# Four value buffers and a new order on the sync queue and on GpSimd in a fused attention and expert kernel

## The chip, the cores and the metric

The kernel runs on one core of a Trainium2 chip. The metric is the device time of one execution in microseconds (us). The kernel before takes 1774.02 us, the median of three runs between 1773.19 and 1776.74.

Five engines work at the same time and meet at semaphores only: TensorE (PE) multiplies matrices, VectorE (DVE), ScalarE (ACT) and GpSimd (POOL) compute on tiles, and the sync engine (SP) issues transfers. Each engine takes its instructions in the order in which they are written. A wait therefore holds everything that is written behind it on the same engine.

## The reference

32 sequences of 100 tokens (model width 512) pass one attention layer over the first 100 rows of a context, and then a feed-forward layer of a shared expert and 16 routed ones:

```python
q = (Q @ WQ.T).reshape(B, Sq, NHEAD, D_K).transpose(0, 2, 1, 3)      # 16 heads of 32
scores = jnp.einsum('bhqd,bhkd->bhqk', q, k) / jnp.sqrt(jnp.float32(D_K))
attn = jax.nn.softmax(jnp.where(causal, scores, -jnp.inf), axis=-1)
y = jnp.einsum('bhqk,bhkd->bhqd', attn, v)
x = x + (y.transpose(0, 2, 1, 3).reshape(B, Sq, D_MODEL) @ Wfc.T + bfc)
x = x + _L0_ffn_ref(_layernorm(x, axis=-1), ...)   # top-k routing, gelu(g) * u, shared expert
```

The layer norm ahead of the attention is folded into the projections and the scores.

## The kernel before

The program has two stages: `attention`, up to about 512 us, and `feed_forward`. The change touches only the first.

The attention runs in steps n = 0 to 34. The unit of a step is a batch (one sequence of 100 rows), but values, output projection and second layer norm work on tiles of 128 rows, 25 in all. Tile k belongs to a step in two ways. `v_tile(n)` is the tile whose first row lies in batch n + 1: its values are computed by TensorE at the end of step n (`values`) and copied to the buffer `vt` by ScalarE (`vt_copy`). `o_tile(n)` is the tile whose last row lies in batch n - 2: it is projected in step n, its bias is added, and it is normalised and turned in steps n and n + 1. Since 128 does not divide by 100, some steps have no such tile. A step that has an `o_tile` is called a step with a tile below.

In step n TensorE computes the score products of batch n (`scores`), turns the probabilities of batch n - 1 in four parts (`p_turn` 0 to 3), projects the tile, computes up to two parts of the next group's keys and queries (`kq`), attends batch n - 1 (`attend`, after which it raises `PV_full`) and computes `values`. VectorE takes the masked scores (`masks`), their maxima (`peaks`, whose small multiplication is line 727), and the reciprocals of the sums (`invert`). ScalarE computes the exponentials and splits tiles in a high part. GpSimd multiplies the probabilities with the reciprocals, in two halves of eight heads: `normalise(n, 0)` in step n and `normalise(n - 1, 1)` in the step after. It also adds the bias to the residual tile `xres` (`add_bias`), computes the low parts of context and x (`ctx_low`, `x_low`) and the factors of the layer norms (`rstd2` for a tile, `rstd1` for a group of four batches). `p_turn` 0 and 1 wait for `normalise(m, 0)`, 2 and 3 for `normalise(m, 1)`; `scores` of a batch wait for `yT_lo` of the batch two before.

The sync queue places a tile's values in the buffers `v` of the batches (`place_values`, line 359): two or three pieces, since a tile reaches into two or three batches. A piece for batch m waits until batch m - VB has been attended, as it takes that batch's buffer (`v[m % VB]`, VB = 3). In the same step, behind that, stand the store of the normalised tile, the loads of x, the slices of context and x, the store of `x2` (line 403, after the addition `residual` on VectorE) and the load of the next `xres` (line 352).

Of the kernel before, what the change touches and what calls it, by code (L numbers as in the profile page):

```python
# [21 lines left out]
P = 128  # L22
# [7 lines left out]
GT = GB * SQ  # L30
# [72 lines left out]
def attention(nc, t, handover):  # L103
    ctx = ExitStack()
    with ctx:
# [3 lines left out]
        def sem(name):  # L109
            return ctx.enter_context(nc.semaphore(name))  # L110

        CR, CX, YR, VB = 2 * GT, 96, 2 * P, 3
        w = {m: Halves(ctx, nc, "w" + m, [P, KC, D]) for m in "qvo"}
        w["k"] = handover.tokens
        xin = sb("xin", [P, KC, D])
# [82 lines left out]
        def has(n):  # L198
            return 0 <= n < B
# [65 lines left out]
        def last_batch(tile):  # L265

            return (P * tile + P - 1) // SQ

        def v_tile(n):

            tiles = [k for k in range(NT) if P * k // SQ == n + 1]
            return tiles[0] if tiles else None

        def o_tile(n):

            tiles = [k for k in range(NT) if last_batch(k) == n - 2]
            return tiles[0] if tiles else None
# [42 lines left out]
        @block.sync  # L320
        def _(sp):
            def load_w(m, i):
                src = t.w[m].rearrange("(k p) n -> p k n", p=P)[:, :, i * HD:(i + 1) * HD]
                sp.dma_start(stages[m, i].rearrange("p (k n) -> p k n", k=KC), src).then_inc(w_in[m, i], 16)

            def load_x(m):
                ge(sp, ln1_stats, m - GB + 1)
                sp.dma_start(xin[0:SQ, m % GB, :], t.x[ds(m * SQ, SQ), :]).then_inc(x_in[m % GB], 16)

            def load_slice(m, kind):  # L330

                if m < (GB if kind == "x" else 2 * GB) + 2:
                    sp.wait_ge(ctx_lo, 2 * GB)
                else:
                    sp.wait_ge(xT_lo if kind == "x" else ctx_lo, m - 1)
                src = (t.xT if kind == "x" else t.ctxT).rearrange("(k p) n -> p k n", p=P)
                sp.dma_start(raw(m, kind), src[:, :, ds(m * SQ, SQ)]).then_inc(raw_sem(m, kind), 16)

            def store_turned(tile):

                sp.wait_ge(x2T_lo, tile + 1)
                for side, dst in ((x2T.hi, t.x2T_hi), (x2T.lo, t.x2T_lo)):
                    sp.dma_start(dst[:, :, ds(tile * P, P)], side[:, :, out_slot(tile)].bitcast(f32))\
                        .then_inc(x2T_out[tile % 2], 16)

            def store_logits(tile):
                sp.wait_ge(lgT_done, tile + 1)
                sp.dma_start(t.logitsT[:, ds(tile * P, P)], lgT[:, tile % 2, :]).then_inc(lgT_out[tile % 2], 16)

            def load_xres(tile):  # L350
                ge(sp, x2_done, tile)
                sp.dma_start(xres[:, :], t.x[ds(tile * P, P), :]).then_inc(xres_in, 16)

            def place_values(tile):

                sp.wait_ge(vt_done, tile + 1)
                for m, r0, r1, q0, q1 in pieces_of(tile):
                    ge(sp, PV_full, m - VB + 1)
                    sp.dma_start(v[m % VB][q0:q1, :], vt[tile % 2][r0:r1, :]).then_inc(v_in[tile % 2], 16)

            load_w("k", 0)
            sp.dma_start(craw[:, :, :], t.ctxT.rearrange("(k p) n -> p k n", p=P)[:, :, 0:GT]).then_inc(craw_in, 16)
            load_w("k", 1)
            sp.dma_start(xin[:, :, :], t.w["q"].rearrange("(k p) n -> p k n", p=P)).then_inc(wq_in, 16)
            sp.dma_start(x0raw[:, :, :], t.xT.rearrange("(k p) n -> p k n", p=P)[:, :, 0:GT]).then_inc(x0raw_in, 16)
            load_w("v", 0)
            load_w("v", 1)
            load_w("o", 0)
            sp.wait_ge(w_lo["k"], 1)
            load_w("o", 1)  # L370
            sp.dma_start(mask[:, :], t.mask).then_inc(consts_in, 16)
            sp.dma_start(bias[:, :], t.bfc.partition_broadcast(P)).then_inc(consts_in, 16)
            sp.dma_start(gate_raw[:, :, :], t.gateT.rearrange("(k p) n -> p k n", p=P)).then_inc(gate_in, 16)
            sp.wait_ge(ctx_lo, GB)
            sp.dma_start(craw[:, :, :], t.ctxT.rearrange("(k p) n -> p k n", p=P)[:, :, GT:2 * GT]).then_inc(craw_in, 16)
            sp.wait_ge(wq_lo, 1)
            for m in range(GB):
                load_x(m)
            for m in (0, 1):
                load_slice(2 * GB + m, "c")  # L380
                load_slice(GB + m, "x")
            load_x(GB)
            load_xres(0)

            def step(n):
                g, b = divmod(n, GB)
                tile, turned, routed = o_tile(n), o_tile(n - 1), o_tile(n - 2)
                if v_tile(n - 1) is not None:
                    place_values(v_tile(n - 1))
                if turned is not None:  # L390
                    sp.wait_ge(xn2_done, turned + 1)
                    sp.dma_start(t.xn2[ds(turned * P, P), :], xn2[:, :]).then_inc(xn2_out, 16)
                if has(n + GB + 1):
                    load_x(n + GB + 1)
                for m in ctx_steps(n):
                    if m + 2 < B:
                        load_slice(m + 2, "c")
                for m in x_steps(n):
                    if m + 2 < B:
                        load_slice(m + 2, "x")  # L400
                if tile is not None:
                    sp.wait_ge(x2_done, tile + 1)
                    sp.dma_start(t.x2[ds(tile * P, P), :], x2[:, tile % 2, :]).then_inc(x2_out[tile % 2], 16)
                    if tile + 1 < NT:
                        load_xres(tile + 1)
                if routed is not None:
                    store_logits(routed)
                if n == GB * (NG - 2) + 2:
                    sp.wait_ge(ctx_lo, B)
                    sp.wait_ge(xT_lo, B)  # L410
                    sp.dma_start(handover.unit, t.wgu[0, :, 0, :]).then_inc(handover.unit_in, 16)
                    sp.wait_ge(B_full, full("kq", NG - 1, KC - 1))
                    for i in range(2):
                        sp.wait_ge(x2T_out[i], 32 * (N0 // P // 2))
                    for dst, src in ((handover.tokens.hi, t.x2T_hi), (handover.tokens.lo, t.x2T_lo)):
                        sp.dma_start(dst[:, :, :].bitcast(f32), src[:, :, 0:N0]).then_inc(handover.tokens_in, 16)
                if turned is not None:
                    store_turned(turned)
                if n == B + 2:
                    store_logits(o_tile(n - 1))  # L420

            for n in range(B + 3):
                step(n)
            sp.wait_ge(xn2_out, 16 * NT)
            for i in range(2):
                tiles = (NT + 1 - i) // 2
                sp.wait_ge(x2_out[i], 16 * tiles)
                sp.wait_ge(x2T_out[i], 32 * tiles)
                sp.wait_ge(lgT_out[i], 16 * tiles)

        @block.gpsimd
        def _(pool):
# [18 lines left out]
            def x_low(m):  # L451
                pool.wait_ge(xT_hi, m + 1)
                low_part(nc.gpsimd, xT.lo[:, :, tokens(m)], raw(m, "x"), xT.hi[:, :, tokens(m)]).then_inc(xT_lo, 1)
# [23 lines left out]
            def normalise(m, h):  # L477
                heads = slice(h * HH, (h + 1) * HH)
                scores = probs[0:SQ, m % 2, :].rearrange("p (h k) -> p h k", h=NH)[:, heads, :]
                pool.wait_ge(inverted, 2 * m + h + 1)  # L480
                pool.tensor_tensor(scores, scores, total[:, m % 2, heads].unsqueeze(2).broadcast_to([SQ, HH, SQ]),
                                   ALU.mult).then_inc(normed, 1)
# [19 lines left out]

            def step(n):
                tile = o_tile(n)
                if tile is not None:
                    add_bias(tile)
                if has(n - 1):
                    normalise(n - 1, 1)
                for m in ctx_steps(n):
                    ctx_low(m)  # L510
                for m in x_steps(n):
                    x_low(m)
                if tile is not None:
                    rstd2(tile)
                if has(n) and n % GB == GB - 1 and n < B - 1:
                    rstd1(n // GB + 1)
                if has(n):
                    normalise(n, 0)

            for n in range(B + 3):  # L520
                step(n)
# [1035 lines left out]
```

## Time and profile before

| | us |
|---|---|
| median of three runs | 1774.02 |
| the profiled execution | 1773.24 |
| its span, first to last instruction | 1771.6 |
| TensorE busy in the span | 1691.5 |
| VectorE, ScalarE, GpSimd busy | 856.5, 777.9, 452.4 |

Busy time is an average over two stages with different limits, so it has to be read by stretch. The granted clock is TensorE's share of its full 2.4 GHz; it has two levels, 1.00 and 0.50.

### The profile page before, as it was taken

The numbers are of one execution on the slowest core, as the hardware profiler recorded it, in microseconds if no ns is written. First come the engines' busy times: TensorE is split into PE (matmuls) and PEld (weight loads), VectorE is DVE, ScalarE is ACT, GpSimd is POOL, SyncE is SP. The second block draws the span as 40 slices with busy tenths as digits, with TensorE's granted clock in tenths as the row PEclk, the third lists the DMA queues.
The fourth block names the chain that finished last, engine by engine and source line by source line (L and its number), as shares of the span: only waits on it lengthen the run. The fifth ranks groups of instructions, "written<-read, shape, count | busy, mean of one in ns | idle before, by whom it ended". The sixth has DMA issues, their size and how long they took to land.

```text
span 1771.6 us, 29599 instructions
## 1 busy us (share of the span) xinstructions
PE 1691.5 (95%) x10896; PEld 1535.2 (87%) x10896; DVE 856.5 (48%) x1383; ACT 777.9 (44%) x2064; POOL 452.4 (26%) x516
## 2 busy tenths in 40 slices
PE   7899998999779999999999999999999999999997
PEld 6787877878658999999999999999999999999996
DVE  5676666667733332221245545445454555545441
ACT  4766666666632211111134444444444444444441
POOL 3455445444350040000011212112222220121111
PEclk9999999999979999999999999999999999999999
DMA  6354344344362242221245555445555554555521
GB/s 213 81 150 125 101 144 129 106 131 155 97 204 76 78 74 72 72 71 59 83 146 172 146 157 159 147 149 158 155 149 157 155 150 143 158 154 160 154 42 18
DMA packets 143389, 223.82 MB, mean 126 GB/s; under 512 B 40522, under 2 KB 78398, under 8 KB 143294
## 3 DMA queue, kind: packets, MB, share of 16 engines
q1 hardware_dynamic: 126494, 183.93, 33.2%
q0 software_dynamic: 16800, 38.60, 9.8%
q8 instruction: 61, 1.00, 0.2%
q14 instruction: 34, 0.28, 0.0%
HBM read 170.32 MB, written 45.60 MB: 122 GB/s over the span
## 4 chain that ended last, share of the span: by engine, by line
PE 69%; DVE 1%; ACT 1%; issue 0%; POOL 0%
PE psG L81 8%; PE psG L83 8%; PE psG L82 8%; PE psU L83 8%; PE psU L81 8%; PE psU L82 8%; PE psY L81 7%; PE psY L82 7%; PE psY L83 7%; PE psY L1272 1%; DVE h_lo L88 0%; DVE hg L1457 0%; ACT h_hi L1318 0%; ACT hg L1344 0%; POOL out L1188 0%
## 5 line engine op out<-in xcount | busy, mean ns | idle before, releaser
L1344 ACT ACTIVATE hg<-psG 128x384 f32<-128x384 f32 (+1 forms) x192 | 95.3, 496 | 599.5 <-PE psU L83 599.5
L1457 DVE TENSOR_TENSOR hg<-psU,hg 128x384 f32<-128x384 f32 (+1 forms) x192 | 108.2, 563 | 457.9 <-ACT hg L1344 457.9
L81 PE MATMUL psY<-dn_hi,h_hi 128*128 128x512 f32 x584 | 229.7, 393 | 1.8 <-DVE h_lo L88 1.8
L597 ACT ACTIVATE probs<-probs,peak 100x100 f32<-100x100 f32 x512 | 185.9, 365 | 103.5 <-DVE peak L727 103.5
L83 PE MATMUL psY<-dn_hi,h_lo 128*128 128x512 f32 x584 | 230.7, 395 | 0.0
L82 PE MATMUL psY<-dn_lo,h_hi 128*128 128x512 f32 x584 | 230.2, 394 | 0.0
L1174 POOL DMA_INDIRECT xg<-after_attention_normed,idx_gather x48 | 48.0, 1000 | 549.9 <-PE psY L1272 535.6
L88 DVE TENSOR_TENSOR gu_lo<-gu_raw,gu_hi 128x1024 fp32r<-128x1024 f32 x135 | 165.5, 1226 | 46.1 <-ACT gu_hi L1318 46.1
L88 DVE TENSOR_TENSOR h_lo<-hg,h_hi 128x384 fp32r<-128x384 f32 (+1 forms) x192 | 108.3, 564 | 121.9 <-ACT h_hi L1318 121.9
L1318 ACT ACTIVATE h_hi<-hg 128x384 fp32r<-128x384 f32 (+1 forms) x192 | 101.7, 530 | 128.4 <-DVE hg L1457 128.4
L1318 ACT ACTIVATE gu_hi<-gu_raw 128x1024 fp32r<-128x1024 f32 x135 | 141.4, 1047 | 0.7 <-DMA gu_raw<-in_wgu 0.7
L81 PE MATMUL psG<-wk_then_tokens_hi,gu_hi 128*128 128x384 f32 (+1 forms) x384 | 133.4, 347 | 5.6 <-DVE gu_lo L88 5.6
L83 PE MATMUL psG<-wk_then_tokens_hi,gu_lo 128*128 128x384 f32 (+1 forms) x384 | 131.8, 343 | 0.0
L82 PE MATMUL psG<-wk_then_tokens_lo,gu_hi 128*128 128x384 f32 (+1 forms) x384 | 131.6, 343 | 0.0
L81 PE MATMUL psG<-xT_hi,gu_hi 128*128 128x384 f32 x384 | 130.7, 340 | 0.0
L83 PE MATMUL psU<-wk_then_tokens_hi,gu_lo 128*128 128x384 f32 (+1 forms) x384 | 130.2, 339 | 0.0
L82 PE MATMUL psU<-wk_then_tokens_lo,gu_hi 128*128 128x384 f32 (+1 forms) x384 | 130.2, 339 | 0.0
L81 PE MATMUL psU<-wk_then_tokens_hi,gu_hi 128*128 128x384 f32 (+1 forms) x384 | 130.1, 339 | 0.0
L81 PEld LDWEIGHTS psY<-dn_hi,h_hi 128*128 128x128 f32 x584 | 109.8, 188 | 23.3 <-DVE h_lo L88 2.7
L83 PEld LDWEIGHTS psY<-dn_hi,h_lo 128*128 128x128 f32 x584 | 109.6, 188 | 23.4
L83 PE MATMUL psG<-xT_hi,gu_lo 128*128 128x384 f32 x384 | 129.3, 337 | 0.0
L82 PE MATMUL psG<-xT_lo,gu_hi 128*128 128x384 f32 x384 | 128.9, 336 | 0.0
(173 smaller groups left out, 3854.3 us busy)
## 6 DMA issues: line engine op xcount, KB each, us to landing
gu_raw<-in_wgu SPq DMA_DIRECT2D x135, 512.0 KB, 4.3
dn_raw<-in_wdn SPq DMA_DIRECT2D x136, 256.0 KB, 3.3
xin<-in_x SPq DMA_DIRECT2D x32, 200.0 KB
xres<-in_x SPq DMA_DIRECT2D x25, 256.0 KB, 3.6
after_attention<-x SPq DMA_DIRECT2D x25, 256.0 KB, 3.1
after_attention_normed<-xn SPq DMA_DIRECT2D x25, 256.0 KB, 2.6
normed_turned_hi<-x2T_hi SPq DMA_DIRECT2D x25, 256.0 KB, 2.7
normed_turned_lo<-x2T_lo SPq DMA_DIRECT2D x25, 256.0 KB, 2.9
```

The costliest lines, as they stand in the source:

```text
L81: nc.tensor.matmul(out, lhs.hi[li], rhs.hi[ri], start=first, stop=False)
L82: nc.tensor.matmul(out, lhs.hi[li], rhs.lo[ri], start=False, stop=False)
L83: return nc.tensor.matmul(out, lhs.lo[li], rhs.hi[ri], start=False, stop=last)
L88: return eng.tensor_tensor(lo, whole, hi.bitcast(f32), ALU.subtract)
L597: last = nc.scalar.activation(scores, scores, ACT.Exp, bias=peak[:, m % 2, h:h + 1], scale=DK ** -0.5, accum_out=total[:, m % 2, h:h + 1])
L1174: pool.indirect_dma_start(xg[:, i, :], None, t.xn2, bass.IndirectOffsetOnAxis(ap=idx_gather[:, i:i + 1], axis=0))\
L1272: last = nc.tensor.transpose(X[:, k * P:(k + 1) * P], xg[:, i, k * P:(k + 1) * P], ident[:, :])
L1318: return nc.scalar.activation(out, in_, ACT.Copy)
L1344: nc.scalar.activation(hg[:, f % 2, 0:n], G[f % 2][:, 0:n], ACT.Gelu).then_inc(gelu_done, 1)
L1457: nc.vector.tensor_tensor(hg[:, f % 2, 0:n], U[f % 2][:, 0:n], hg[:, f % 2, 0:n], ALU.mult)\
```

## The change

The number of value buffers goes from three to four. In the sync queue's step, `place_values` stands at the end of step n for `v_tile(n)`, instead of at the start of step n + 1 for the same tile; tile 0 is placed ahead of the steps. On GpSimd `normalise(n - 1, 1)` stands ahead of `add_bias`, and `normalise(n, 0)` ahead of `rstd2` and `rstd1`.

```diff
-        CR, CX, YR, VB = 2 * GT, 96, 2 * P, 3
+        CR, CX, YR, VB = 2 * GT, 96, 2 * P, 4
...
             load_xres(0)
+            place_values(0)
 
             def step(n):
                 g, b = divmod(n, GB)
                 tile, turned, routed = o_tile(n), o_tile(n - 1), o_tile(n - 2)
-                if v_tile(n - 1) is not None:
-                    place_values(v_tile(n - 1))
...
                 if turned is not None:
                     store_turned(turned)
+                if v_tile(n) is not None:
+                    place_values(v_tile(n))
...
                 tile = o_tile(n)
+                if has(n - 1):
+                    normalise(n - 1, 1)
                 if tile is not None:
                     add_bias(tile)
-                if has(n - 1):
-                    normalise(n - 1, 1)
                 for m in ctx_steps(n):
                     ctx_low(m)
                 for m in x_steps(n):
                     x_low(m)
+                if has(n):
+                    normalise(n, 0)
                 if tile is not None:
                     rstd2(tile)
                 if has(n) and n % GB == GB - 1 and n < B - 1:
                     rstd1(n // GB + 1)
-                if has(n):
-                    normalise(n, 0)
```

The sync queue at the end of step 2 and in step 3, before: the three pieces of tile 3 (from `vt` to `v`) and what stands behind them, up to the load of `xres`, with the semaphores that each instruction waits for.

```order
L359 DMA v<-vt 16x512 [waits PV_full,vt_done]
L359 DMA v<-vt 100x512 [waits PV_full]
L359 DMA v<-vt 12x512 [waits PV_full]
L328 DMA xin<-in_x 100x512 [waits ln1_stats]
L337 DMA craw<-in_ctxT 128x4x100 [waits ctx_lo]
L403 DMA after_attention<-x 128x512 [waits x2_done]
L352 DMA xres<-in_x 128x512 [waits x2_done]
```

The same place now:

```order
L359 DMA v<-vt 16x512 [waits vt_done]
L359 DMA v<-vt 100x512 [waits PV_full]
L359 DMA v<-vt 12x512 [waits PV_full]
L328 DMA xin<-in_x 100x512 [waits ln1_stats]
L337 DMA craw<-in_ctxT 128x4x100 [waits ctx_lo]
L402 DMA after_attention<-x 128x512 [waits x2_done]
L352 DMA xres<-in_x 128x512 [waits x2_done]
```

No instruction has moved. The piece of batch m waits for a count of `PV_full` of m - 3 now and of m - 2 before; for the first piece here that count has become 0 and the wait has gone.

GpSimd from the end of step 7 to the beginning of step 9, before (line 481 is `normalise`, 488 `add_bias`, 88 with `cT_lo` and `xT_lo` `ctx_low` and `x_low`, 469 to 475 `rstd2`; the first row is `normalise(7, 0)`):

```order
L481 TENSOR_TENSOR probs<-probs,total 100x800
L488 TENSOR_TENSOR xres<-xres,bias_sb 128x512
L481 TENSOR_TENSOR probs<-probs,total 100x800
L88 TENSOR_TENSOR cT_lo<-craw,cT_hi 128x4x64
L88 TENSOR_TENSOR cT_lo<-craw,cT_hi 128x4x100
L88 TENSOR_TENSOR xT_lo<-craw,xT_hi 128x4x100 x2
L469 TENSOR_SCALAR mv<-mv 128x1
L471 TENSOR_TENSOR mv<-mv,half 128x1
L472 TENSOR_SCALAR offset<-mv 128x1
L475 TENSOR_TENSOR offset<-offset,mv 128x1
L481 TENSOR_TENSOR probs<-probs,total 100x800
L488 TENSOR_TENSOR xres<-xres,bias_sb 128x512
```

The same stretch now, from `normalise(7, 1)` on (all line numbers are one higher):

```order
L482 TENSOR_TENSOR probs<-probs,total 100x800
L489 TENSOR_TENSOR xres<-xres,bias_sb 128x512
L88 TENSOR_TENSOR cT_lo<-craw,cT_hi 128x4x64
L88 TENSOR_TENSOR cT_lo<-craw,cT_hi 128x4x100
L88 TENSOR_TENSOR xT_lo<-craw,xT_hi 128x4x100 x2
L482 TENSOR_TENSOR probs<-probs,total 100x800
L470 TENSOR_SCALAR mv<-mv 128x1
L472 TENSOR_TENSOR mv<-mv,half 128x1
L473 TENSOR_SCALAR offset<-mv 128x1
L476 TENSOR_TENSOR offset<-offset,mv 128x1
L482 TENSOR_TENSOR probs<-probs,total 100x800
L489 TENSOR_TENSOR xres<-xres,bias_sb 128x512
```

`add_bias` now stands between `normalise(7, 1)` and the split of the context instead of ahead of `normalise(7, 1)`, and `normalise(8, 0)` stands ahead of the four instructions of `rstd2` instead of behind them.

## Rows read from the trace of the kernel before

**Rows 1.** The page, its first line.

```profile
span 1771.6 us, 29599 instructions
```

**Rows 2.** Busy us (and instructions) by stretch; then granted clock, DMA share, GB/s.

```profile
37.96:488.63 450.67, 405.64 (x4089) 344.06 (x4088) 303.06 (x572) 295.06 (x1270) 217.38 (x250) 0.97 0.43 124
...
512.17:1771.60 1259.43, 1244.12 (x6560) 1155.09 (x6560) 527.07 (x779) 460.16 (x756) 215.64 (x239) 0.99 0.43 124
```

**Rows 3.** TensorE's waits from 40 to 512: us in total, times, longest.

```profile
PE psA L889 <- DVE yT_lo L88: 14.4, 9, 4.1
PE psA L872 <- POOL probs L481: 13.7, 6, 4.0
...
PE psB L872 <- POOL probs L481: 6.8, 2, 5.4
```

**Rows 4.** Timeline of TensorE: start, us, instruction, [idle before, what ended it].

```profile
167.25 0.47 PE L872 MATMUL psA<-ident,probs 100*100 100x100 f32 x3 [2.13 <-POOL probs L481]
...
177.06 0.59 PE L889 MATMUL psA<-kT,qT 32*100 32x100 f32 x13
...
191.92 0.70 PE L889 MATMUL psA<-kT,qT 32*100 32x100 f32 x20
...
290.14 0.60 PE L889 MATMUL psA<-kT,qT 32*100 32x100 f32 x15 [1.45 <-DVE yT_lo L88]
...
310.74 0.70 PE L889 MATMUL psA<-kT,qT 32*100 32x100 f32 x20
```

**Rows 5.** Timeline of the sync queue in step 8; the us include the wait.

```profile
144.06 11.28 SPq L359 DMA_DIRECT2D v<-vt  x3
...
158.47 0.43 SPq L352 DMA_DIRECT2D xres<-in_x  x1
```

**Rows 6.** Timeline of VectorE: the residual addition of step 8, `yT_lo` in step 9.

```profile
150.90 0.69 DVE L748 TENSOR_TENSOR x<-psD,xres 128x512 f32<-128x512 f32 x1
...
174.74 0.57 DVE L88 TENSOR_TENSOR yT_lo<-psA,yT_hi 128x400 fp32r<-128x400 f32 x1 [2.35 <-ACT yT_hi L526]
```

**Rows 7.** Timeline of GpSimd in steps 7 to 9.

```profile
141.52 1.28 POOL L488 TENSOR_TENSOR xres<-xres,bias_sb 128x512 f32<-128x512 f32 x1
145.61 1.52 POOL L481 TENSOR_TENSOR probs<-probs,total 100x800 f32<-100x800 f32 x1 [2.81 <-DVE total L732]
...
148.79 2.05 POOL L88 TENSOR_TENSOR xT_lo<-craw,xT_hi 128x400 fp32r<-128x400 f32 x2
...
164.44 1.28 POOL L488 TENSOR_TENSOR xres<-xres,bias_sb 128x512 f32<-128x512 f32 x1 [7.79 <-DMA xres<-in_x]
```

**Rows 8.** The sync queue's own waits from 40 to 512.

```profile
SPq L359 <- PE psA L926: 53.6, 6, 9.1
```

**Rows 9.** By stretch, as rows 2: two of the half-clock stretches.

```profile
168.16:171.57 3.41, 3.41 (x34) 2.79 (x32) 1.53 (x4) 2.21 (x11) 3.04 (x6) 0.50 0.52 116
...
362.72:366.13 3.41, 3.41 (x25) 3.10 (x16) 1.62 (x5) 1.91 (x9) 2.50 (x5) 0.50 0.32 106
```

**Rows 10.** VectorE's line 727: all of it (ns min/median/max), then step 8's.

```profile
L727 DVE TENSOR_SCALAR peak<-peak x64: 170/172/2544, 42.4 to 483.7; 100x8 f32<-100x8 f32 x64
...
148.34 1.53 DVE L727 TENSOR_SCALAR peak<-peak 100x8 f32<-100x8 f32 x1
```

**Rows 11.** Timeline of VectorE and of GpSimd at the last batch.

```profile
485.99 0.20 DVE L732 RECIPROCAL total<-total 100x8 f32<-100x8 f32 x1
...
485.59 0.21 POOL L469 TENSOR_SCALAR mv<-mv 128x1 f32<-128x1 f32 x1 [6.02 <-DVE mv L755]
...
487.06 1.52 POOL L481 TENSOR_TENSOR probs<-probs,total 100x800 f32<-100x800 f32 x1
```

**Rows 12.** Timeline of GpSimd at the end of step 23, VectorE's next `masks`.

```profile
380.38 1.05 POOL L462 TENSOR_TENSOR mv<-mv,half 100x4 f32<-100x4 f32 x1
...
381.60 1.52 POOL L481 TENSOR_TENSOR probs<-probs,total 100x800 f32<-100x800 f32 x1 [0.17 <-DVE total L732]
...
386.19 1.05 DVE L714 SCALAR_TENSOR_TENSOR probs<-psA,mv,mask_sb 100x800 f32<-100x800 f32 x1 [2.68 <-PE psA L889]
```

## The prediction

> **What bounds the kernel now.** The page comes first: a span of 1771.6 us [rows 1]. The table by stretch then splits it [rows 2]. The feed-forward stage, from 512.17 on, takes 1259.4 us with TensorE busy for 1244.1, and no edit touches it. In the 450.7 us of attention steps TensorE is busy for 405.6; the 45 us that are left, and what the clock loses, are all that this change can win. The list of TensorE's waits names the parts [rows 3]: the score products waited for `yT_lo` (14.4 us, 9 times), the second pair of turns (`p_turn` 2 and 3, into psA) for GpSimd's second `normalise` (13.7 us, 6 times, the longest 4.0), the first pair for the first `normalise` (6.8 us, twice).
>
> Next I looked for those six waits in TensorE's timeline; the one of step 9 is shown, 2.13 us before 167.25 [rows 4]. They lie in steps 4, 9, 13, 18, 22 and 27. Each follows a step that opens with placing a value tile of three pieces (tiles 3, 7, 10, 14, 17, 21: those whose first row lies more than 72 rows into its batch). These preceding steps (3, 8, 12, 17, 21, 26; I call them short) run no `values`.
>
> The chain of step 9 is read backwards. In step 8 the sync queue sat on the three pieces of a value tile for 11.28 us from 144.06: the third piece needs PV_full of batch 7, which is attended late in that same step. Only at 158.47 did it issue the load of `xres` for the next tile [rows 5], although the addition that this load waits for ended at 151.59 (150.90 + 0.69) [rows 6]. `add_bias` therefore waited 7.79 us and ran from 164.44 to 165.72, and `normalise(8, 1)`, behind it on GpSimd, could not start earlier, though nothing else was missing [rows 7]. The queue lost 53.6 us in six such waits, 9.1 us at the longest [rows 8].
>
> **The change part by part.**
> Moving `place_values` from a step's start to the end of the step ahead: the printed order of the sync queue is the same row for row. Between the two places stands no other instruction, so the term is 0.
>
> Four buffers: the third piece now needs PV_full of one batch less, which is attended in the step ahead of the queue's position and before `vt_done`, on which the queue waits anyway. The six waits of 53.6 us go. What is late next on that queue is `x2_done`. In step 8 the `xres` load would go out near 152.1 (151.59 and some 0.5 for the store ahead of it). If it takes as long as now, from 158.47 to the start of `add_bias` at 164.44, it is there at 158.1, six us earlier than now, and `add_bias` stands behind a `normalise` that needs step 9's own first `masks`. So it finds its data.
>
> Second `normalise` ahead of `add_bias`: even a late `xres` can no longer hold it. Either edit alone frees the six turns, which makes this the safest term: **-13.7 us** [rows 3]. Bounds: -14 and, if half of it only moves to the next wait, -7.
>
> Clock. After three of these six waits the granted clock stood at 0.50 (1.2 instead of 2.4 GHz) for 3.41 us, from 168.16 (the wait before it ended at 167.25) and again from 362.72 in step 22 [rows 9]; the third such stretch lies in step 18. Work of 3.41 us at half speed takes 1.7 us at full speed, so 3 x 1.7 = **-5.1 us**. A fourth such stretch, early in step 9, follows a wait of the score products, which I leave in. Bounds: 0 (the drops fall elsewhere) and -6.8.
>
> A check by like steps: steps 10 and 18 hold the same TensorE instructions. From score products to the next, step 10 took 14.86 us (177.06 to 191.92) and step 18 took 20.60 (290.14 to 310.74) [rows 4]. The difference of 5.74 is the wait of 4.0 and one clock loss of 1.7, so nothing else was hiding under the wait.
>
> The price of `add_bias` in the new place. Before, it mostly ran in GpSimd's idle time ahead of the step: 141.52, with `normalise(7, 1)` only at 145.61 [rows 7]. Now it runs behind that, 147.1 to 148.4, and pushes `ctx_low` and `x_low` back by 1.28 us. VectorE's small multiplication in `peaks` is held while GpSimd works: it took 0.172 us in the median, 2.54 at the most, and 1.53 in step 8, where it came at 148.34 [rows 10], some 0.06 before the new end of `add_bias`. The price is 0.06 if it slips in there, and 1.1 if the next instruction of 1.05 us goes first (`x_low`, 2.05 for two [rows 7]). I take 1.1, since the row of step 8 shows a hold past the end of one instruction. Behind it wait the exponentials, `yT_lo` and the next score products.
> The Trainium skill (SBUF — State Buffer, section Who interferes with whom) says that a VectorE `tensor_scalar` and a GpSimd instruction take turns on a shared port pair, and that the later one blocks until the earlier has finished. The 1.53 us beside 0.172 agree that it blocks; that it lasted beyond the running instruction does not. By the page every hold would end with `add_bias`, this term would be near 0, and the sum 1.0 us lower.
>
> Who pays it: in a PE-bound step `yT_lo` ended at 175.31 (174.74 + 0.57) [rows 6] and the score products began at 177.06 [rows 4]; 1.75 us of cover hide 1.1. In the six short steps there is no cover (six of the nine waits for `yT_lo` stand there). Of these, 8, 12, 17 and 21 split context and x and are already held (1.53 in step 8), so they change by a few tenths either way; step 26 has no context left to split; step 3 pays in full. Term: **+1.0 us**. Bounds: -1 and 6 x 1.1 = +6.6.
>
> First `normalise` ahead of `rstd2` and `rstd1`: it gains only where the reciprocal is there before `rstd2` has finished and TensorE waits. That is the last batch: reciprocal done at 486.19 (485.99 + 0.20), `rstd2` from 485.59 on, `normalise` at 487.06 [rows 11], TensorE waiting 5.4 us for it [rows 3]. It can start near 486.26: **-0.8 us**. The reverse side: `rstd2` (1.5 us, 485.59 to 487.06) and `rstd1` end later. In step 23 `rstd1` ended at 381.43 (380.38 + 1.05), `normalise` ran from 381.60 and the next group's `masks` began at 386.19 [rows 12]. In the new order `normalise` (1.52), `rstd2` (1.5) and `rstd1` (1.05 and a short instruction, some 1.4) run in a row from 381.6 to about 386.0. Cover of 0.2 us: nothing is paid, but up to 1 us each in the five steps that end a group and carry a tile if the held multiplication makes the reciprocal late (bounds 0 and +5).
>
> Sum: -13.7 - 5.1 + 1.0 - 0.8 = -18.6 us, against the profiled execution's own 1773.24 us (span 1771.6 and 1.6 around it): 1754.6. The median of the three runs is 0.8 higher, 1774.02, so I write 1755.
>
> **The rivals.**
> First, the price reaches TensorE: the multiplication is held in all six short steps and `rstd1` is late at five groups' starts. For it speaks the cover of only 0.2 us; against it that four short steps pay already. -18.6 + 5.6 (6.6 for 1.0) + 5 = -8, about 1765.
> Second, the wait moves instead of going: the turns come earlier, but the score products behind them then wait for ScalarE's exponentials. Against it stands step 10, which needed 14.86 us with the same work. Half the gain, 1764.
> Third, slower: `add_bias` in mid-step holds the multiplication in every one of the 17 steps up to 23 that have a tile, and in the nine of them that also split x the second multiplication too. 17 x 1.1 + 9 x 1.05 = 28 us against 19.6 gained: 1782. It decides only if the 1.75 us of cover is used up in the PE-bound steps as well; a single hold of 1.1 doesn't do that.
> Fourth, it doesn't do what it says: the sync queue is held by something else and the turns by another input: 1773. That the move leaves the order as it was speaks for it, that two edits independently remove the same wait against it.
>
> **How the numbers follow.** Forecast 0.69 (1750 to 1760 with the clock's bounds), first rival 0.14, second 0.07, third 0.04, fourth 0.06. 0.2% is 3.5 us, about what a measurement of this kernel tells from no change: faster 0.90, same 0.06, slower 0.04. The range 1749 to 1766 holds the forecast and most of the first two rivals.
>
> **What would show it.** Sync queue: no wait on PV_full at the placing of values, and `xres` landing before the second `normalise` in steps 9, 13, 18, 22, 27. TensorE: no wait of psA turns for GpSimd; the waits of score products for `yT_lo` still near 14 us; step 18 near 14.9 us. Clock: no 0.50 stretch in steps 9 to 22 but the one that follows the score products. VectorE: the multiplication's total hold larger than now, with `add_bias` ahead of it. The forecast is wrong if the score products' waits grow by more than 6 us, or if `masks` begin to wait for `rstd1`.

## The result, and the profile after

The changed kernel takes 1766.70 us (median of 6 runs, 1765.63 to 1768.33); the kernel before, run beside it, takes 1773.61 us (6 runs, 1772.99 to 1777.51). The ratio is 0.9956, 95% interval 0.9943 to 0.9969. It is faster by 6.9 us, where 18.6 were forecast. The profiled execution took 1766.76 us.

The page's first line and the table by stretch of the changed kernel (columns as in [rows 2]; the stretches are cut at the same instructions as there):

```profile
span 1765.2 us, 29598 instructions
...
38.20:481.18 442.98, 407.75 (x4090) 346.43 (x4089) 315.98 (x572) 292.52 (x1269) 216.19 (x245) 0.97 0.44 126
505.30:1765.20 1259.90, 1244.49 (x6560) 1154.91 (x6560) 527.12 (x779) 460.09 (x756) 216.35 (x239) 0.99 0.43 124
```

The attention steps lost 7.69 us (450.67 to 442.98), the feed-forward stage grew by 0.47, and what lies ahead and in between by 0.8: the 6.4 us of the span come from the steps. The waits say of what they are made. TensorE's, from 40 to 512 (us in total, times, longest):

```profile
PE psA L890 <- DVE yT_lo L88: 18.2, 9, 4.1
...
PE psB L873 <- POOL probs L482: 6.1, 2, 4.6
```

Against [rows 3], the row of psA turns that wait for GpSimd (13.7 us, 6 times) is gone altogether. The row of score products that wait for `yT_lo` grew from 14.4 to 18.2 us, and the last batch's wait went from 5.4 to 4.6.

The sync queue's and GpSimd's waits over the same time, and the sync queue's timeline in step 8:

```profile
SPq L359 <- ACT vt L527: 83.1, 24, 7.6
...
POOL xres L489 <- DMA xres<-in_x: 0.7, 1, 0.7
...
145.03 2.32 SPq L359 DMA_DIRECT2D v<-vt  x3
...
154.26 0.43 SPq L352 DMA_DIRECT2D xres<-in_x  x1
```

The queue waits only for the values themselves (`vt`), no longer for an attended batch (53.6 us in [rows 8]). The three pieces take it 2.32 us instead of 11.28 [rows 5], and the load of `xres` goes out at 154.26 instead of 158.47; GpSimd waited for it once, 0.7 us, where it had waited 46.1 us in 10 waits. So the change does all that it says. What it costs is seen on VectorE, in the group of the small multiplication in `peaks` (busy us, mean ns | idle before), first before, then changed:

```profile
L727 DVE TENSOR_SCALAR peak<-peak 100x8 f32<-100x8 f32 x64 | 25.9, 405 | 2.2
```

```profile
L728 DVE TENSOR_SCALAR peak<-peak 100x8 f32<-100x8 f32 x64 | 39.9, 623 | 2.2
```

64 multiplications take 14.0 us more. Step 8 shows how. The timeline of GpSimd, VectorE and ScalarE in the changed kernel:

```profile
146.61 1.53 POOL L482 TENSOR_TENSOR probs<-probs,total 100x800 f32<-100x800 f32 x1 [1.37 <-DVE total L733]
148.09 1.29 POOL L489 TENSOR_TENSOR xres<-xres,bias_sb 128x512 f32<-128x512 f32 x1
149.35 1.73 POOL L88 TENSOR_TENSOR cT_lo<-craw,cT_hi 128x256 fp32r<-128x256 f32 x2
151.05 2.03 POOL L88 TENSOR_TENSOR xT_lo<-craw,xT_hi 128x400 fp32r<-128x400 f32 x2
...
149.34 2.77 DVE L728 TENSOR_SCALAR peak<-peak 100x8 f32<-100x8 f32 x1
...
152.15 0.38 ACT L598 ACTIVATE probs<-probs,peak 100x100 f32<-100x100 f32 x1 [4.86 <-DVE peak L728]
```

GpSimd works from 146.61 to 153.08 without a gap. The multiplication arrives at 149.34, while `add_bias` is in its last 0.04 us, and is done at 152.11: it is held through the rest of `add_bias`, both context splits and the first of the two x splits (a split of 1.02 us that ends near 152.07). Before, the same multiplication took 1.53 us from 148.34 [rows 10]. The exponentials begin 0.04 us after it, and `yT_lo` and the next score products come behind them. The multiplication waits for no semaphore of GpSimd, only for the reduction ahead of it on its own engine, so the engines do not meet at semaphores only.

Those score products open the next step, and each set waits for `yT_lo`. TensorE's timeline behind the short steps 3, 8, 12, 17 and 21, then the table by stretch of the five places where the clock stood at 0.50 between 60 and 437:

```profile
86.07 1.20 PE L890 MATMUL psA<-kT,qT 32*100 32x100 f32 x32 [1.75 <-DVE yT_lo L88]
159.01 1.34 PE L890 MATMUL psA<-kT,qT 32*100 32x100 f32 x24 [2.80 <-DVE yT_lo L88]
218.30 0.96 PE L890 MATMUL psA<-kT,qT 32*100 32x100 f32 x32 [2.08 <-DVE yT_lo L88]
290.47 0.77 PE L890 MATMUL psA<-kT,qT 32*100 32x100 f32 x22 [2.68 <-DVE yT_lo L88]
348.86 1.19 PE L890 MATMUL psA<-kT,qT 32*100 32x100 f32 x32 [2.21 <-DVE yT_lo L88]
...
86.64:90.05 3.41, 3.41 (x32) 2.95 (x25) 1.21 (x3) 2.13 (x6) 1.73 (x4) 0.50 0.13 48
158.32:165.14 6.82, 6.13 (x48) 5.28 (x49) 4.99 (x9) 3.40 (x12) 4.91 (x8) 0.50 0.49 148
219.76:223.17 3.41, 3.41 (x12) 2.73 (x11) 3.41 (x6) 1.31 (x3) 2.60 (x2) 0.50 0.29 89
291.44:294.85 3.41, 3.41 (x13) 2.96 (x14) 3.35 (x6) 1.05 (x2) 2.54 (x4) 0.50 0.45 130
349.46:352.88 3.42, 3.42 (x31) 2.96 (x25) 2.78 (x5) 1.35 (x4) 1.90 (x4) 0.50 0.30 95
```

The same places in the kernel before (step 17's is in [rows 4]), and its two half-clock stretches that [rows 9] does not show:

```profile
85.43 0.79 PE L889 MATMUL psA<-kT,qT 32*100 32x100 f32 x24 [1.36 <-DVE yT_lo L88]
156.78 0.87 PE L889 MATMUL psA<-kT,qT 32*100 32x100 f32 x27 [2.25 <-DVE yT_lo L88]
217.93 0.88 PE L889 MATMUL psA<-kT,qT 32*100 32x100 f32 x28 [1.31 <-DVE yT_lo L88]
351.67 0.87 PE L889 MATMUL psA<-kT,qT 32*100 32x100 f32 x27 [1.42 <-DVE yT_lo L88]
...
157.92:161.33 3.41, 3.41 (x14) 2.93 (x13) 3.41 (x6) 0.00 (x1) 0.00 (x0) 0.50 1.12 299
301.28:304.69 3.41, 3.41 (x35) 3.06 (x36) 1.93 (x4) 1.15 (x6) 1.81 (x5) 0.50 0.48 128
```

With step 26, where the wait is 1.36 us in both, the six waits were 9.15 us together before and are now 12.88. Each of the first five stands beside a stretch at 0.50 (1.2 instead of 2.4 GHz), 20.5 us of them in all; before there were four stretches of 3.41 us, 13.6 in all. From 437 to 512 both kernels have 27.3 us at 0.50, and neither has any ahead of 60. A stretch costs half its length, so in these two executions the clock takes 3.4 us more than before instead of 5.1 less.

The account of the steps in the two profiled executions is then: -13.7 (the waits that went), +3.8 (18.2 - 14.4), +3.4 (half of 20.47 - 13.64), -0.8 (the last batch) = -7.3, and the stretch of the steps says -7.69.

The clock's part differs from one execution of a kernel to the next. Each has its mean granted clock on record; the span times what is missing to 1.00 is what the clock cost it. That is about 23 us in the profiled execution of the kernel before (0.987), but 28.5 us in the mean of the 27 others that ran beside the experiments (0.981 to 0.988), and 27.4 in the mean of the changed kernel's six (0.983 to 0.986). Over all executions the clock therefore cost about as much as before: the +3.4 belongs to the profiled pair, and the gain of 5.1 is absent from both accounts.

### The profile page after: what moved, and what is told of

It reads as the page before. It is cut to its first block, busy times and chain, and to the rows that moved or that the text cites. A ratio compares the mean times of both kernels' runs of the same rounds, so it can differ in the third digit from the quotient of the medians.

```text
span 1765.2 us, 29598 instructions
## 1 busy us (share of the span) xinstructions
PE 1694.6 (96%) x10896; PEld 1537.8 (87%) x10896; DVE 869.5 (49%) x1383; ACT 776.2 (44%) x2064; POOL 453.2 (26%) x516
## 4 chain that ended last, share of the span: by engine, by line
PE 70%; DVE 1%; ACT 1%; issue 0%; POOL 0%
PE psG L81 8%; PE psG L83 8%; PE psG L82 8%; PE psU L81 8%; PE psU L83 8%; PE psU L82 8%; PE psY L81 7%; PE psY L82 7%; PE psY L83 7%; PE psY L1273 1%; DVE h_lo L88 0%; DVE hg L1458 0%; ACT h_hi L1319 0%; ACT hg L1345 0%; POOL out L1189 0%
## 5 line engine op out<-in xcount | busy, mean ns | idle before, releaser
L88 DVE TENSOR_TENSOR gu_lo<-gu_raw,gu_hi 128x1024 fp32r<-128x1024 f32 x135 | 165.6, 1226 | 46.1 <-ACT gu_hi L1319 46.1
L482 POOL TENSOR_TENSOR probs<-probs,total 100x800 f32<-100x800 f32 x64 | 97.5, 1524 | 215.9 <-DVE total L733 215.9
```

Source lines behind the costliest of these rows:

```text
L88: return eng.tensor_tensor(lo, whole, hi.bitcast(f32), ALU.subtract)
```

## The experiments

Three theories stood after this reading. A: `add_bias` in the middle of GpSimd's row holds the multiplication longer, the short steps pass that to TensorE, and the longer waits cost the clock. B: `rstd2` and `rstd1`, now behind the first `normalise`, are late for `masks`, a wait which had grown (VectorE's waits, before and then changed):

```profile
DVE probs L714 <- POOL mv L462: 0.4, 1, 0.4
```

```profile
DVE probs L715 <- POOL mv L463: 8.9, 4, 2.9
```

C: the clock drops where it likes, whatever the kernel does. The medians of four kernels (`add_bias` first, `rstd2` and `rstd1` first, four buffers alone, no multiplication in the changed order) stand against 1776.57 us (12 runs of the kernel before), those of the other four against 1774.72 (15 runs).

What the expectations call the hold is the multiplication's busy time beyond 64 x 0.172 = 11.0 us: 14.9 us before and 28.9 in the changed kernel.

**One edit undone (A).** The addition goes back ahead of the second `normalise`; all else is as in the changed kernel.

```
-                if has(n - 1):
-                    normalise(n - 1, 1)
                 if tile is not None:
                     add_bias(tile)
+                if has(n - 1):
+                    normalise(n - 1, 1)
```

> The changed kernel with add_bias back ahead of the second normalise; four buffers and the first normalise ahead of rstd2 and rstd1 stay. Theory A (add_bias in mid-step makes GpSimd's chain longer, it holds VectorE's small multiplication of peaks 1 to 2.8 us instead of 0.2 to 1.5, and in the six short steps this reaches the score products, whose longer waits also cost clock): the hold falls from 29 us back to some 12 to 15, the score products' waits from 18.2 to about 14.5, fewer half-clock stretches before 440 us, time 1754 to 1759. Theory B (the loss comes from rstd2 and rstd1 behind the first normalise, which makes masks and the scaling late): nothing changes, 1765 to 1768. Theory C (which waits lose clock is chance): 1757 to 1766 with no order among the variants.

Measured: 1753.70 us (1752.18 to 1757.43), ratio 0.9885 [0.9853, 0.9916]. Its rows (the multiplication, TensorE's wait, VectorE's wait for `mv`, the stretch from 60 to 437):

```profile
L728 DVE TENSOR_SCALAR peak<-peak 100x8 f32<-100x8 f32 x64 | 22.8, 356 | 2.2
...
PE psA L890 <- DVE yT_lo L88: 14.4, 9, 4.0
...
DVE probs L715 <- POOL mv L463: 11.2, 5, 2.8
...
60.00:437.00 377.00, 357.36 (x3645) 304.64 (x3645) 263.01 (x503) 256.04 (x1094) 192.40 (x223) 1.00 0.45 132
```

The multiplication is back below what it was, the score products wait 14.4 us again, and no part of this stretch runs at 0.50. `masks` wait even longer than in the changed kernel, 11.2 us, and it costs nothing that can be seen. This is what A expected (the time is 0.3 us below its range, and the hold 11.8 us).

**The other edit undone (B).** `rstd2` and `rstd1` go back ahead of the first `normalise`.

```
-                if has(n):
-                    normalise(n, 0)
                 if tile is not None:
                     rstd2(tile)
                 if has(n) and n % GB == GB - 1 and n < B - 1:
                     rstd1(n // GB + 1)
+                if has(n):
+                    normalise(n, 0)
```

> The changed kernel with rstd2 and rstd1 back ahead of the first normalise; four buffers and the second normalise ahead of add_bias stay. Theory A: hold and score waits as in the changed kernel, masks no longer wait for rstd1 (8.9 us to about 1), time 1764 to 1768. Theory B: the lost gain comes back, 1754 to 1759. Theory C: 1757 to 1766.

Measured: 1768.34 us (1765.68 to 1768.74), ratio 0.9956 [0.9941, 0.9970].

```profile
L728 DVE TENSOR_SCALAR peak<-peak 100x8 f32<-100x8 f32 x64 | 39.7, 621 | 2.2
...
PE psA L890 <- DVE yT_lo L88: 18.7, 9, 4.0
...
DVE probs L715 <- POOL mv L463: 0.4, 1, 0.4
```

The wait of `masks` is gone and the time is where it was, 0.3 us above A's range. B falls.

**Four buffers alone.** `VB` 4 and the placing of values at the step's end stay; both edits on GpSimd are undone (the two diffs above together).

> Four buffers alone (with the placing at the end of the step, which changes no order); GpSimd's order as in the kernel before. Theory A: the six waits for the second normalise are gone, the hold is that of the kernel before (about 15 us), time 1754 to 1759. Theory B: the same, 1754 to 1759. If it stays near 1766 both fall, and the four buffers or the earlier transfers themselves cost the difference.

Measured: 1755.25 us (1754.92 to 1756.43), ratio 0.9889 [0.9860, 0.9917], 21.3 us below the kernel before. TensorE's timeline and the only stretch at 0.50 between 60 and 437:

```profile
156.13 1.14 PE L890 MATMUL psA<-kT,qT 32*100 32x100 f32 x28 [2.25 <-DVE yT_lo L88]
...
156.60:160.01 3.41, 3.41 (x35) 3.00 (x28) 2.53 (x5) 2.23 (x6) 1.92 (x2) 0.50 0.35 109
```

The six waits are gone here as well, the multiplication takes 22.8 us and the score products wait 15.0. One stretch at half clock is left of four, the one behind the 2.25 us of step 8. These are the forecast's two large terms, the turns and the clock, brought by half of the change; its two small terms belong to GpSimd's order, which this kernel leaves as it was. That its median lies so near the forecast is therefore in part luck.

**GpSimd's order alone.** Three buffers, all else as in the changed kernel.

```
-        CR, CX, YR, VB = 2 * GT, 96, 2 * P, 4
+        CR, CX, YR, VB = 2 * GT, 96, 2 * P, 3
```

> GpSimd's new order with three buffers as before. The sync queue waits for PV_full again (53.6 us, 6 times), so xres is late in the steps after the short ones, but the second normalise no longer stands behind it. Theory A (add_bias in mid-step lengthens the hold of the multiplication, which the short steps pass on to the score products and to the clock): no psA turn waits for normalise, holds near 29 us, score waits near 18, half-clock stretches in the short steps, time 1764 to 1769, the same as the whole change. If the four buffers are needed for the gain of 13.7 us, 1774 to 1780.

Measured: 1767.87 us (1765.97 to 1771.34), ratio 0.9963 [0.9951, 0.9976].

```profile
SPq L359 <- PE psA L927: 54.2, 6, 9.7
...
PE psA L890 <- DVE yT_lo L88: 17.2, 8, 4.0
```

The queue loses its 54.2 us as before, and no turn waits for GpSimd all the same: either edit alone frees the six turns, and the order brings the price with it (the multiplication takes 37.3 us, and four stretches at 0.50 between 60 and 437). So the order alone gains 6.9 us, about what the whole change gains; on top of the four buffers it only costs.

**The held instruction removed, in the changed order.** The multiplication turned the row maximum into the exponential's bias. Here the sign is put into the centred weights of q (the mask is subtracted instead of added) and the scale into the reciprocal deviation, so that a minimum gives the bias directly.

```
-                nc.vector.tensor_reduce(top, scores, AX.X, ALU.max).then_inc(peaked, 1)
-                dve.wait_ge(peaked, 2 * m + h + 1)
-                nc.vector.tensor_scalar(top, top, -DK ** -0.5, None, ALU.mult).then_inc(shift_done, 1)
+                nc.vector.tensor_reduce(top, scores, AX.X, ALU.min).then_inc(shift_done, 1)
...
-                pool.tensor_scalar(var, var, EPS, None, ALU.add).then_inc(ln1_eps, 1)
+                pool.tensor_scalar(var, var, EPS, float(DK), ALU.add, ALU.mult).then_inc(ln1_eps, 1)
...
-                                                scale=DK ** -0.5, accum_out=total[:, m % 2, h:h + 1])
+                                                scale=-1.0, accum_out=total[:, m % 2, h:h + 1])
```

> The changed kernel's order, but without the small multiplication in peaks: WQ is centred with the other sign, rstd1 gives the factor already scaled by the root of the head width, masks subtracts the mask, and the minimum is the shift itself; the exponential takes scale -1. All results are computed as before. Theory A: nothing is left that GpSimd can hold there, each short step's wait for yT_lo falls by the hold of 1 to 2.8 us and no longer costs clock: score waits from 18.2 to under 10, time 1745 to 1753. Theory B: masks still wait for rstd1, and only 64 times 0.2 us of VectorE's work goes, time 1762 to 1767. Theory C: score waits fall, the clock's losses stay, 1756 to 1762.

Measured: 1751.17 us (1749.79 to 1755.87), ratio 0.9867 [0.9834, 0.9901].

```profile
L726 DVE TENSOR_REDUCE peak<-probs 100x8 f32<-100x800 f32 x64 | 60.1, 975 | 0.0
...
PE psA L888 <- DVE yT_lo L88: 12.5, 8, 3.9
```

GpSimd's order is that of the changed kernel, with `add_bias` in mid-step, and the whole price is gone: the score products wait 12.5 us (under 10 were expected: 1.23 to 1.42 us stay in each short step without any hold), and one stretch at 0.50 is left between 60 and 430, at 335.45. So the price came by the hold; the next kernel tries whether the place of `add_bias` costs in another way. The reduction takes 975 ns in the mean, as it does in the changed kernel: it isn't held, although it runs beside the same GpSimd row.

**Both: `add_bias` first and no multiplication.** The two edits above joined.

> Four buffers, add_bias ahead of the second normalise, first normalise ahead of rstd2, and no small multiplication in peaks (signs and scale folded into WQ, rstd1, masks and the exponential; all results computed). Theory A: with nothing to hold, the place of add_bias no longer matters: 1748 to 1752, within 2 us of the changed order without the multiplication (1751.2). If the place of add_bias costs by another way than the hold, it is 4 us or more below that one.

Measured: 1752.93 us (1751.80 to 1755.20), ratio 0.9874 [0.9848, 0.9901], with the score products again at 12.5 us in 8 waits. Without the multiplication the place of `add_bias` makes no difference that can be measured (1751.17 and 1752.93 lie in each other's intervals); the median is 0.9 us above what was expected.

**Where the addition stands in the row.** Two readings of the hold were open: that its place counts (an addition behind the splits harms nobody), or that the length of GpSimd's unbroken row counts. `add_bias` goes behind the splits:

```
-                if tile is not None:
-                    add_bias(tile)
                 for m in ctx_steps(n):
                     ctx_low(m)
                 for m in x_steps(n):
                     x_low(m)
+                if tile is not None:
+                    add_bias(tile)
```

> The changed kernel with add_bias behind ctx_low and x_low instead of ahead of them: GpSimd's row of instructions is as long as in the changed kernel, but the multiplication meets the split of x in it, as in the kernel before. Theory A1 (what counts is which instruction it meets): hold 12 to 16 us, score waits 14 to 15, time 1753 to 1758, a few tenths of it for the residual that now waits for add_bias. Theory A2 (what counts is the length of the row): hold near 29 us, time 1764 to 1768.

Measured: 1767.61 us (1764.96 to 1768.26), ratio 0.9952 [0.9935, 0.9968]: as slow as the changed kernel. GpSimd and VectorE in step 12 of this kernel, then of the one with `add_bias` first:

```profile
208.69 2.05 POOL L88 TENSOR_TENSOR xT_lo<-craw,xT_hi 128x400 fp32r<-128x400 f32 x2
210.70 1.29 POOL L489 TENSOR_TENSOR xres<-xres,bias_sb 128x512 f32<-128x512 f32 x1
...
208.92 1.85 DVE L728 TENSOR_SCALAR peak<-peak 100x8 f32<-100x8 f32 x1
```

```profile
203.47 2.05 POOL L88 TENSOR_TENSOR xT_lo<-craw,xT_hi 128x400 fp32r<-128x400 f32 x2
...
203.69 0.85 DVE L728 TENSOR_SCALAR peak<-peak 100x8 f32<-100x8 f32 x1
```

With `add_bias` first, the multiplication comes 0.22 us into the two x splits and is done after the first (204.54, with one more behind it). With `add_bias` last, it also comes 0.23 us into them, and is done only after the second (210.77), with the addition behind it. In the changed kernel it took 2.08 us in this step, through a context split and the first x split. In all of these, as in step 8 above, it gets in when one instruction of GpSimd's row is left, so in these steps a longer row behind its arrival makes a longer hold. It is a pattern of these steps and not a law: of the changed kernel's 21 holds over 0.3 us, 11 end with one instruction left, 9 with none (1.09 us in step 3, through the end of `add_bias` and the one context split) and one with two; and in the kernel before a hold of 1.10 us in step 4 ended after the first instruction with four still behind it.

**Only the short steps.** `add_bias` goes first in steps 3, 8, 12, 17, 21 and 26 alone.

```
+                short = n in (3, 8, 12, 17, 21, 26)
+                if short:
+                    add_bias(tile)
                 if has(n - 1):
                     normalise(n - 1, 1)
-                if tile is not None:
+                if tile is not None and not short:
                     add_bias(tile)
```

> The changed kernel with add_bias ahead of the second normalise in the six short steps (3, 8, 12, 17, 21, 26) alone; in the 19 others it stays behind it. Theory A, only the short steps pay: the holds of the others remain (hold about 21 us), score waits back to 14 to 15, no half-clock stretch right after a short step, time 1753 to 1758. If the holds in the other steps cost too, 1759 to 1766.

Measured: 1757.06 us (1756.40 to 1758.55), ratio 0.9895 [0.9869, 0.9922].

```profile
L731 DVE TENSOR_SCALAR peak<-peak 100x8 f32<-100x8 f32 x64 | 36.0, 563 | 2.2
...
PE psA L893 <- DVE yT_lo L88: 14.5, 9, 4.0
...
158.20:161.61 3.41, 3.41 (x12) 2.74 (x11) 3.41 (x6) 1.21 (x3) 2.64 (x2) 0.51 0.35 113
```

36.0 of the 39.9 us of multiplication stay (a hold of 25.0, where 21 was expected), and the time falls to within 3.4 us of the kernel with `add_bias` first everywhere. One stretch at half clock is left behind a short step, step 8, where none was expected. Holds in the steps that TensorE bounds are covered, as the prediction said; the six short steps carry nearly the whole price.

C falls too as the whole cause: the kernels part into those with long holds in the short steps (1766.7 to 1768.3) and those without (1751.2 to 1757.1), and none lies in between. The mean clocks of all executions say the same as the traces: the clock cost 27.4 to 30.0 us, in the mean of a kernel's executions, in the four with long holds there and 18.9 to 21.9 in the five without. The fastest of them, the one without the multiplication, has a ratio of 0.9867 and beats both kernels; the five fastest aren't told apart by their intervals.

## Why the prediction missed

The direction was right, the size wrong: 1766.70 lies 0.7 above the range's end. The steps, in the order of the prediction:

- **Placing at the step's end, and four buffers.** As written: the queue doesn't wait for an attended batch any more, and `xres` is on time. Its load in step 8 went out at 154.26, later than the 152.1 that were worked out, without harm.
- **The six turns, -13.7.** Right: the row is gone. That either edit alone does it was right too, by the kernels with four buffers alone and with the order alone.
- **The price of `add_bias` in mid-step, +1.0: this is the step that failed.** The hold was sized from one row, 1.53 us in step 8, as the rest of the running instruction and one more (1.1 us; it put `x_low` there, but in the printed order the two context splits stand behind `add_bias`). [rows 10] already had a hold of 2.54 us. The row to work from was GpSimd's own, end to end: with the addition in it, the multiplication is held 2.77 us in step 8, and 2.08 or 2.09 in steps 12, 17 and 21, where it was 0.85 before. In all four the hold grew by 1.23 or 1.24 us, nearly the 1.28 us of the addition. And the sentence that steps 8, 12, 17 and 21 "are already held" and change by a few tenths was wrong: their waits grew by 0.55, 0.77, 1.23 and 0.79 us, while step 3, put down at the full 1.1, paid 0.39. Together the score products' waits grew by 3.8 us.
- **The clock, -5.1.** It followed from the step above: the three stretches after the turns went, as the kernel with four buffers alone shows (one of four is left), but four of the five longer waits of the score products stand beside a new one, and behind the fifth, step 8's, the old one became twice as long. Measured +3.4 in the profiled pair, so there 8.5 us of the 11.3 that were missed in the steps are the clock's and 2.8 the waits'. Over all executions the kernel with `add_bias` first loses 18.9 us to the clock and the changed one 27.4, again 8.5 for the price of the order. Step 18 shows both sides: it took 16.46 us (290.47 to 306.93) against 20.60 before and the 14.9 that were to show it, since a half-clock stretch (291.44) still lies in it. The prediction counted only the microseconds of a wait that grows and not what TensorE's clock does after it. It named a case itself, the stretch behind a wait of the score products (2.25 us, behind step 8), "which I leave in". Its own sign of error, that these waits grow by more than 6 us, did not show, as it counted no clock.
- **The last batch, -0.8.** Right: with that order undone the wait is 5.4 us again. Its reciprocal, normalisation and first turns in the changed kernel:

```profile
479.33 0.19 DVE L733 RECIPROCAL total<-total 100x8 f32<-100x8 f32 x1
479.60 1.52 POOL L482 TENSOR_TENSOR probs<-probs,total 100x800 f32<-100x800 f32 x1 [5.72 <-DVE total L733]
481.18 1.57 PE L873 MATMUL psB<-ident,probs 100*100 100x100 f32 x8 [4.57 <-POOL probs L482]
```

The normalisation starts 0.08 us after the reciprocal, and the wait is 4.57 instead of 5.37 us.

- **`rstd1` late.** `masks` did begin to wait for it (8.9 us, 4 times), which the prediction had put as a sign of error; the kernel with that order undone shows that it costs nothing measurable.
- **The rivals.** The first, that the price reaches TensorE, gave 1765 and came true in its first half: the multiplication held in the short steps. Its other half, `rstd1`, did not; in its place stood the clock, so its number lies near the measured one by luck. The third, slower, needed the 1.75 us of cover to be used up in the other steps; the kernel with `add_bias` first in the short steps alone shows that the cover mostly holds.

In step 8 the multiplication was held to 2.77 us, though the instruction that ran at its arrival had 0.04 us left; the reduction beside it took 975 ns in the mean, with the multiplication and without it. The Trainium skill (SBUF — State Buffer, section Who interferes with whom) says that a VectorE `tensor_scalar` can contend with GpSimd for a shared port pair, that whoever comes first has the pair for its whole instruction while the other blocks, and that a reduction never contends on trn2. The runs agree with the blocking and on the reduction, and differ on when the block ends. The prediction gave the sum by that rule as 1.0 us lower; the measured term went the other way.

Open: which wait costs the clock. Over the ten kernels, 36 waits of the score products in the short steps were 1.23 to 1.46 us long, and one of them (1.42 us, without the multiplication) has a half-clock stretch behind it. At 2.25 to 2.31 us in step 8 there is one in three kernels (before, four buffers alone, the short steps alone) and none in one (`add_bias` first); at 1.71 to 1.75 us in step 3 there is one in three kernels and none with three buffers. One kernel's executions differ too: the four with `add_bias` first took 1752.18 to 1757.43 us, with mean clocks of 0.992 down to 0.986. Four kernels (four buffers alone, `rstd2` and `rstd1` first, the order alone, `add_bias` first without the multiplication) have 3.4 to 10.2 us at half clock ahead of 60, where the others have none; what brings it isn't known. That the stretches behind the short steps go when the long waits go is shown; what decides a single one is not. Why GpSimd's row lets the multiplication in where it does stays open as well.

## What to carry to other kernels

When an instruction is moved into another engine's unbroken row of work, size the hold on its neighbour by the row that is left at its arrival and not by the one instruction, and look for the steps in which that neighbour has no cover: here five of them decided it. A wait of TensorE that grows is to be priced with the half-clock stretch that may follow it, which here cost more than the wait. If two edits remove the same wait, try each alone: here the one that left GpSimd's order as it was gave 1755.25 us, and the other removed the same wait but brought its own price, 1767.87.

## What the runs showed that was not expected

A VectorE instruction of 0.17 us was held up to 2.77 us, over three whole GpSimd instructions and the end of a fourth, and got in when one of the row was left. Taking it out of the program altogether (64 times, 39.9 us of VectorE's busy time in the changed kernel) gave 1751.17 us, though VectorE is busy for less than half of the span.
